# Head product of three layers on 32x64 tiles in four banks, summed by VectorE, in a Fourier-layer and transformer kernel

## The chip, the cores and the metric

The kernel runs on the 8 cores of one Trainium2 chip, each with 8 of the 64 images. A core has TensorE (matrix product into the eight banks of PSUM), VectorE, ScalarE, GpSimd, and SyncE, which issues the transfers. The metric is the device time of the slowest core in microseconds. All times of single operations are from one profiled execution, on its slowest core, core 4.

## The reference

A Fourier neural operator with four layers turns each 64x64 image into a 64x64 array; two transformer blocks on this array (64 tokens of width 64 for each image) follow. Cut to what matters:

```python
def fourier_layer(x, fw_i):
    x_ft = jnp.fft.rfft2(x, s=(M, N), norm='ortho')
    lo = jnp.einsum('bixy,ioxy->boxy', x_ft[:, :, :M1, :M2], w_lo)
    hi = jnp.einsum('bixy,ioxy->boxy', x_ft[:, :, -M1:, :M2], w_hi)
    ...
    return jnp.fft.irfft2(out_ft, s=(M, N), norm='ortho')

# token block: 32 channels, layers i = 0..3
h = conv1x1([x, grid], p_w, p_b)
h = h + conv1x1(relu(conv1x1(fourier_layer(h, fw[i]), w1[i]) + b1[i]), w2[i]) + b2[i]
out = q2 @ relu(q1 @ h + q1_b) + q2_b          # the head, 4 middle channels
# then: attention with decay, two experts of 8, causal attention, two experts of 8
```

The residual sum is linear, so the head's first product is the sum over the layers of (q1 w2[i]) r_i, where r_i is layer i's relu. The kernel adds it up layer by layer. This sum is what the change is about.

## The kernel before

All orders are written out by hand: each engine has its own program, and semaphores join them. In a layer the work goes through these steps, all on TensorE with ScalarE and VectorE between them:

- **d product** (L691): forward transform along x of the last layer's spectrum; ScalarE and VectorE copy it out.
- **lift** (L546): product with w2 on 32x32 tiles, six parts (three groups g, two halves a); VectorE adds each group to the running spectrum and the two engines place it in a block diagonal.
- **mode mixing** (L577): nine groups on 128x64 tiles, products copied out in turn by ScalarE and VectorE.
- **transposes** (L587), combined by ScalarE and VectorE into `y_spectrum`.
- **W1 product** (L599), four parts; ScalarE rounds each to float16 (`y_split_h`), VectorE keeps the rest (`y_split_l`).
- **T product** (L616), inverse transform along x, four per layer, copied as `t_h` (ScalarE) and `t_l` (VectorE).
- **U product** (L640), inverse along y, eight units n per layer, each in two banks; ScalarE takes the relu as `r_h`, VectorE the rest `r_l`.
- **G product** (L656), forward along y of unit n - 1; GpSimd or VectorE split it.

The head's product is `q_product` (L678): weights `t.q` (128 rows, 128 columns: 4 middle channels by 32 values of y), moving operand `r`, 512 columns. A unit n is two pairs by three float16 steps by two row halves, 12 matmuls on 64x128 tiles, one bank for each y half. For layers 0 to 2 it is kept back a layer: all units of `r` stay in SBUF, and the next layer's order takes the product in half units (`fill`) where TensorE would wait. At layer 3 it follows each U product. GpSimd makes the weights (`q_split`) and, for layers 1 and 2, adds the sums that ScalarE copies out of the two banks to `head_acc` (`head_share`).

```python
if l > 0:
    fill(2)                 # then 3 d products, lift
fill(LIFT_FILL)             # 1; then mixing and transposes
if l > 0:
    fill(2)                 # then 4 W1 parts
fill(5)                     # then T product 0
fill(6)                     # then the loop over n
```

In PSUM three pairs of banks, T, U and G, and two single ones, Q0 and Q1, keep their roles in all layers, but for odd U units in Q0 and Q1.

Of the kernel before, what the change touches and what calls it, by code (L numbers as in the profile page):

```python
# [9 lines left out]
BH, BQ = 2, 4  # L10
KX, KY = 2 * M, M
K4, KXI = 4, 6
# [3 lines left out]
OP, O2, KYP = 16, 2, 16  # L16
COLS = B * S
# [34 lines left out]
        "w2_c": (32, L * C), "q1_t": (32, MID), "odd_even": (32, 128), "own_pair": (32, OP), "eye": (128, Y32), "q2s": (128, 1), "q2b": (128, 1)}  # L52
# [22 lines left out]
def dft_constants():  # L75
# [25 lines left out]
    inv_y = np.zeros((OP // O4, O2, KYP, 2, 2, O2, Y32))  # L101
    fwd_y = np.zeros((2, O2, Y32, 2, KY, O2))
    for o in range(O2):
        for h in range(2):
            y = slice(h * Y32, (h + 1) * Y32)
# [21 lines left out]
    gl = np.ones((3, 2, MID, Y32))  # L127
    gl[1] = line.reshape(2, 1, Y32)
# [3 lines left out]
    out["eye"] = Q_SCALE * np.tile(np.eye(Y32), (O4, 1))  # L132
    out["odd_even"] = np.tile(np.repeat(np.eye(O2), Y32, axis=1), (OP, 2))
# [33 lines left out]
def allocate(nc, ctx, d):  # L167
# [19 lines left out]
    t.q_sum = t.d[:].rearrange("p g n -> p (g n)")[:, 0:2 * COLS].rearrange("p (h n) -> p h n", h=2)  # L187
# [7 lines left out]
    t.q = [sb(f"q_{i}", [128, 2, OP, MID, Y32], f16) for i in "hl"]  # L195
    t.q_full = sb("q_full", [128, OP, MID, Y32])
    t.acc = sb("head_acc", [128, 2, COLS])
    t.g0 = sb("image_y_spectrum", [128, BQ, 2, KY])
# [17 lines left out]
    area, used = flat(t.s_bd), [0]  # L216
    t.rope_a, t.rope_b, t.q_t, t.k_t, t.att, t.v = view(GT), view(GT), view(GT, 64), view(GT, 64), view(GT), view(GT // 2)
# [18 lines left out]
def build_program(nc, d, out):  # L236
    f32 = mybir.dt.float32
    ALU, ACT, X_AXIS = mybir.AluOpType, mybir.ActivationFunctionType, mybir.AxisListType.X
    with ExitStack() as ctx:
# [3 lines left out]
        T, U, G = (ctx.enter_context(nc.psum_tensor("bank_" + n, [128, 2 * COLS], f32)) for n in "tug")  # L243
        Q0, Q1 = (ctx.enter_context(nc.psum_tensor("bank_" + n, [128, COLS], f32)) for n in ("q0", "q1"))
        (T0, T1), (U0, U1), (G0, G1) = ((x[:, 0:COLS], x[:, COLS:2 * COLS]) for x in (T, U, G))
        LEFT, RIGHT, LIFTED = (T0, T1, U0), (G0, G1, U1), (G, U, T)
        MIX = (RIGHT, LEFT, RIGHT)
        TB, UB, GB, QB = (T0, T1), (U0, U1), (G0, G1), (Q0[:], Q1[:])
        FULL = ((0, 1, 4, 6, 7), (0, 1, 2, 3))
        HID_BANKS, Y_BANKS = (T0, T1, U0), (U1, G0, G1, Q1)  # L250
        UNITS = L * OG
        SUMS = 5
# [10 lines left out]
        q_step, q_rdy = sem("q_full_step"), sem("q_split")  # L263
# [27 lines left out]
        def w1_out(q):  # L291

            return (T, U, G)[q % 3][:].rearrange("p (j n) -> p j n", j=JP)[:, :, 0:C * KY // JP].rearrange("p j (o n) -> p o j n", o=C)
# [1085 lines left out]
```

## Time and profile before

| | us |
|---|---|
| runs shown | 271.55 and 294.46 (median 283.0) |
| the profiled execution, its own time | 273.25 |
| its span, slowest core (core 4) | 271.4 |
| spans of the other cores | 267.9 to 270.1 |
| granted clock, mean of a core | 0.974 (core 4) to 0.995 |

A profiled execution's span runs from the first to the last instruction; its own time is what the metric counts. Core 4's chain of waits goes through TensorE in the four layers (up to about 217 us); in the token blocks behind them VectorE, ScalarE and GpSimd take turns with it.

### The profile page before, as it was taken

How to read it: one execution, taken by the hardware profiler on the slowest of the kernel's cores; microseconds unless marked ns; L12 is line 12 of the kernel's file. 1: busy time of each engine (PE TensorE's matmuls, PEld its weight loads, DVE VectorE, ACT ScalarE, POOL GpSimd, SP SyncE). 2: the span in 40 equal slices, each digit the busy share in tenths (PEclk: the TensorE clock that was granted, in tenths of full speed). 3: DMA queues.
4: the chain of work that ended last, by engine and by line, in shares of the span. 5: the costliest groups of instructions: out<-in, count | busy, mean ns of one | idle time of the engine just before them, and what ended most of it. 6: DMA issues, size and time to landing. Idle time of an engine off the chain costs nothing.

```text
span 271.4 us, 8171 instructions; the slowest of 8 cores (267.9 to 271.4 us)
## 1 busy us (share of the span) xinstructions
PE 256.1 (94%) x3583; PEld 173.2 (64%) x3583; DVE 149.2 (55%) x358; ACT 117.1 (43%) x225; POOL 112.1 (41%) x95
## 2 busy tenths in 40 slices
PE   8899999999999999999999999999999998899892
PEld 4698645557987565788865657987444355465561
DVE  6244328755343477363318754443466467878684
ACT  2253228744342677253238754442444350651230
POOL 6000393630695366009314640599930023272312
PEclk9999669999999999999999999999999979999999
DMA  6999800000460000001600000000000000000000
GB/s 122 302 259 384 274 23 2 4 2 2 123 230 2 2 2 2 2 2 41 270 0 4 4 2 2 2 4 2 0 2 2 0 0 2 0 2 1 0 0 19
DMA packets 3368, 14.27 MB, mean 53 GB/s; under 512 B 905, under 2 KB 1094, under 8 KB 3206
## 3 DMA queue, kind: packets, MB, share of 16 engines
q1 hardware_dynamic: 3248, 13.67, 15.9%
q8 instruction: 28, 0.46, 0.7%
q10 hardware_dynamic: 86, 0.09, 0.2%
q14 instruction: 6, 0.05, 0.1%
HBM read 13.63 MB, written 0.13 MB: 51 GB/s over the span
## 4 chain that ended last, share of the span: by engine, by line
PE 84%; DVE 7%; ACT 3%; DMA 3%; issue 1%; POOL 1%; ACTq 0%; DVEq 0%
PE bank_q L678 15%; PE bank_u L640 8%; PE bank_q L640 6%; PE bank_g L577 6%; PE bank_g L656 5%; PE bank_q L481 5%; PE bank_t L616 5%; PE bank_u L577 4%; PE bank_t L577 3%; DMA pack_rows<-in_rows 3%; PE bank_t L691 2%; PE bank_t L599 2%; PE bank_g L640 2%; ACT s_block_diagonal L901 2%; PE bank_g L846 2%; DVE r_l L1062 1%
## 5 line engine op out<-in xcount | busy, mean ns | idle before, releaser
L356 POOL TENSOR_TENSOR q_full<-pack_rest,q_w_spread 128x2048 f32<-128x2048 f32 x4 | 14.9, 3718 | 52.6 <-ACT q_w_spread L915 26.6
L1062 DVE SCALAR_TENSOR_TENSOR r_l<-bank_u,r_h 128x512 f16<-128x512 f32 x32 | 20.6, 686 | 25.0 <-ACT r_h L929 25.0
L678 PE MATMUL bank_q<-r_h,q_h 64*128 64x512 f16 x128 | 30.2, 378 | 0.0
L678 PE MATMUL bank_q<-r_h,q_l 64*128 64x512 f16 x128 | 30.1, 376 | 0.0
L678 PE MATMUL bank_q<-r_l,q_h 64*128 64x512 f16 x128 | 30.1, 376 | 0.0
L999 DVE TENSOR_TENSOR t_l<-bank_t,t_h 128x1024 f16<-128x1024 f32 x16 | 19.6, 1225 | 17.7 <-ACT t_h L886 16.4
L481 PE MATMUL bank_q<-zeros 128*128 128x512 f16 x79 | 25.5, 456 | 0.9 <-DVE zeros L988 0.9
L929 ACT ACTIVATE r_h<-bank_u 128x512 f16<-128x512 f32 x32 | 17.4, 595 | 20.6 <-PE bank_u L640 20.6
L886 ACT ACTIVATE t_h<-bank_t 128x1024 f16<-128x1024 f32 x16 | 16.5, 1029 | 13.5 <-PE bank_t L616 13.5
L656 PEld LDWEIGHTS bank_g<-pack_half,r_h 128*128 128x128 f16 x384 | 15.8, 96 | 7.4 <-issue 3.8
L431 POOL TENSOR_TENSOR s_block_diagonal<-s_block_diagonal,minus_half 128x2 f32<-128x2 f32 x8 | 5.6, 696 | 33.8 <-DVE s_block_diagonal L1110 33.8
L656 PE MATMUL bank_g<-pack_half,r_l 128*128 128x48 f16 x192 | 17.5, 183 | 1.7 <-DVE r_l L1062 1.3
L656 PE MATMUL bank_g<-pack_half,r_h 128*128 128x48 f16 x384 | 18.7, 184 | 0.2
L368 POOL TENSOR_TENSOR gs_l<-mode_products,gs_h 128x384 f16<-128x384 f32 x18 | 18.0, 1000 | 1.4
L1062 DVE SCALAR_TENSOR_TENSOR r_l<-bank_q,r_h 128x512 f16<-128x512 f32 x24 | 15.4, 685 | 4.0 <-ACT r_h L929 4.0
L577 PE MATMUL bank_g<-mode_weights,s_block_diagonal 128*64 128x64 f32 x256 | 16.2, 279 | 1.4 <-ACT s_block_diagonal L901 1.4
L577 PEld LDWEIGHTS bank_g<-mode_weights,s_block_diagonal 128*64 128x64 f32 x256 | 15.3, 208 | 3.2 <-ACT s_block_diagonal L901 3.2
L640 PE MATMUL bank_u<-t_h,pack_half 32*128 32x512 f16 x128 | 17.1, 386 | 0.0
L901 ACT ACTIVATE s_block_diagonal<-s_spectrum 32x384 f32<-32x384 f32 x24 | 12.9, 537 | 9.6 <-DVE s_spectrum L1017 5.9
L366 POOL CAST gs_h<-mode_products 128x384 f16<-128x384 f32 x18 | 9.1, 504 | 19.0 <-ACT mode_products L939 19.0
L656 PEld LDWEIGHTS bank_g<-pack_half,r_l 128*128 128x128 f16 x192 | 15.0, 96 | 2.3 <-DVE r_l L1062 2.3
L361 POOL TENSOR_TENSOR q_l<-q_full,q_h 128x2048 f16<-128x2048 f32 x4 | 16.3, 4072 | 0.3
(273 smaller groups left out, 595.2 us busy)
## 6 DMA issues: line engine op xcount, KB each, us to landing
mode_weights<-in_w_modes SPq DMA_DIRECT2D x12, 768.0 KB, 13.5
mode_weights<-in_split SPq DMA_DIRECT2D x1, 2024.0 KB, 8.3
pack_rest<-in_rest SPq DMA_DIRECT2D x1, 559.5 KB, 14.5
head_acc<-in_x_head SPq DMA_DIRECT2D x4, 128.0 KB, 12.4
pack_half<-in_half SPq DMA_DIRECT2D x1, 312.0 KB, 14.9
pack_token<-in_token SPq DMA_DIRECT2D x1, 298.0 KB, 19.3
pack_fwd<-in_fwd SPq DMA_DIRECT2D x1, 160.0 KB, 2.8
pack_first<-in_first SPq DMA_DIRECT2D x1, 134.0 KB, 3.0
```

Source lines behind the costliest of these rows:

```text
L361: P.tensor_tensor(t.q[1][:, l % 2], t.q_full[:], t.q[0][:, l % 2], ALU.subtract).then_inc(q_rdy, 1)
L368: P.tensor_tensor(y_spectrum(t, 1, n), t.g_full[n % 2], y_spectrum(t, 0, n), ALU.subtract).then_inc(gp_low, 1)
L481: mm(bank, t.zeros[:].broadcast_to((128, 128)), t.zeros[:].broadcast_to((128, COLS)), start=True, stop=True)
L577: last = mm(o[:, :, j], t.s_bd[:, g, j, :, 2 * x3 + p], t.modes[l % 2][:, g, j, 2 * x3 + p], start=True, stop=True)
L640: last = mm(u_banks(l, n)[i], c["inv_y_" + b][own, 128 * k:128 * k + 128], t.t1[a][own, n // 2 % 2, k], start=(step == 0), stop=(step == 5))
L656: last = mm(o, t.r[a][:, n, i, 128 * q:128 * q + 128], c["fwd_y_" + b], start=(a == 0 and b == "h"), stop=(a == 1))
L678: last = mm(QB[h], t.q[b][half, l % 2, 2 * n + i].rearrange("p m y -> p (m y)"), t.r[a][half, n, i], start=(first and i == 0 and step == 0 ...
L886: A(t.t1[0][:, n % 2].rearrange("p k (b x) -> p k b x", x=S), T[:].rearrange("p (b k x) -> p k b x", k=2, x=S), cp).then_inc(t_high, 1)
L901: A(placed(t, g, k), spread(t, g, k), cp).then_inc(bd_act, 1)
L929: A(t.r[0][:, n, h], u_banks(l, n)[h], ACT.Relu).then_inc(r_high, 1)
L999: V.tensor_tensor(t.t1[1][:, n % 2].rearrange("p k (b x) -> p k b x", x=S), T[:].rearrange("p (b k x) -> p k b x", k=2, x=S), t.t1[0][:, n ...
L1062: V.scalar_tensor_tensor(t.r[1][:, n, h], u_banks(l, n)[h], 0.0, t.r[0][:, n, h], ALU.max, ALU.subtract).then_inc(r_low, 1)
```

## The change

The layout of y in `r` changes from two halves of 32 to four quarters of 16, so that a block of 32 partitions holds one quarter of y for two channels. The head's product of layers 0 to 2 then has a contraction of 32 rows and 64 columns of weights: 24 matmuls for a unit, on eight tiles (four quarters, each into its own bank; the two pairs of a unit into the two halves of its partitions). The sums are held apart by pair until the end.

- Four banks are needed for the sums, so the eight banks are four pairs a to d, which change roles in each layer (`ROLES`): T, even U, G, odd U. The sums of layer l - 1 stand in the odd-U and G pairs of layer l.
- Lift, mixing, transposes and W1 now share two pairs: the lift's order is by group, its third group waits for the first one's addition, W1's parts 2 and 3 wait for the splits of 0 and 1.
- `fill` takes whole units: 2, 1, 1, then 1 in the middle of W1, 1, 2. In layer 0 the fillers are still empty matmuls, the same in number.
- VectorE adds the four banks into `head_sums` (`head_sum_out`): two sums ahead of the loop over n, one each after the relus of n = 0 and 1. U unit 1, the first two G products, and at layer 3 the first head product wait for them.
- Layer 3 keeps 64x128 tiles and 12 matmuls (`q_product_last`), with its weights in the block diagonal's place.
- GpSimd adds no shares per layer; once, after it has split the token weights, it folds the two pairs' halves together and adds them to `head_acc` (`head_fold`), nine operations. Its weight splits have 1024 columns for 2048, twice for layer 3.
- The small product of the token block (`wvo`) moves from behind the T product into the transposes.

```diff
+        ROLES = [(0, 1, 2, 3), (3, 2, 0, 1), (1, 0, 3, 2), (2, 3, 1, 0)]
+        def q_banks(l):
+            return odd_banks(l + 1) + g_banks(l + 1)
...
-                def head_share(l):
+                def head_fold():
+                    pool.wait_ge(q_out, YQ * (L - 1))
+                    pool.wait_ge(s_add, L * KYG)
                     for h in range(2):
-                        pool.wait_ge(q_out, 2 * (l - 1) + h + 1)
-                        pool.wait_ge(acc_rdy, 2 * l)
-                        P.tensor_tensor(t.acc[:, h], t.acc[:, h], t.q_sum[:, h], ALU.add).then_inc(acc_rdy, 1)
+                        P.tensor_copy(t.crossed[0:64, h], t.sums[64:128, 2 * h]).then_inc(fold_step, 1)
+                        P.tensor_copy(t.crossed[64:128, h], t.sums[0:64, 2 * h + 1]).then_inc(fold_step, 1)
+                    pool.wait_ge(acc_rdy, 2)
+                    for h in range(2):
+                        P.tensor_tensor(t.acc[0:64, h], t.acc[0:64, h], t.sums[0:64, 2 * h], ALU.add).then_inc(fold_step, 1)
+                        P.tensor_tensor(t.acc[64:128, h], t.acc[64:128, h], t.sums[64:128, 2 * h + 1], ALU.add).then_inc(fold_step, 1)
+                    pool.wait_ge(fold_step, 8)
+                    P.tensor_tensor(t.acc[:], t.acc[:], t.crossed, ALU.add).then_inc(acc_rdy, 1)
...
+                    if g == 2:
+                        pe.wait_ge(s_add, l * KYG + 1)
...
-                    for g, a in ((0, 0), (1, 0), (0, 1), (2, 0), (1, 1), (2, 1)):
+                    for g, a in ((0, 0), (0, 1), (1, 0), (1, 1), (2, 0), (2, 1)):
...
-                    if q == 3:
-                        pe.wait_ge(y_low, l * PAIRS + 1)
+                    if q >= 2:
+                        pe.wait_ge(y_low, l * PAIRS + q - 1)
...
+                    elif l > 0:
+                        pe.wait_ge(q_out, YQ * (l - 1) + 3 + n)      # g_product, n = 0, 1
...
+                    for step, (a, b) in enumerate(((0, 0), (0, 1), (1, 0))):      # q_product
+                        for y in range(YQ):
+                            own = slice(32 * y, 32 * y + 32)
+                            for i in range(2):
+                                last = mm(q_banks(l)[y][64 * i:64 * i + 64], t.q[b][own, l % 2, 2 * n + i].rearrange("p m y -> p (m y)"), t.r[a][own, n, i],
+                                          start=(n == 0 and step == 0), stop=(n == OG - 1 and step == 2))
...
+                def q_product_last(n):
+                    if n == 0:
+                        pe.wait_ge(q_rdy, 2 * L + 2)
+                        pe.wait_ge(q_out, YQ * (L - 1))
...
-                    fill(LIFT_FILL)
+                    fill(1, 1)
...
-                    if l > 0:
-                        fill(2)
+                    fill(1)
                     for q in range(PAIRS):
+                        if q == 2:
+                            fill(1)
                         w1_mix(l, q)
-                    fill(5)
+                    fill(1, 5)
...
-                    fill(6)
+                    fill(2, 6)
...
+                    def head_sum_out(y):
+                        dve.wait_ge(q_ps, l * OG)
+                        if l == 1:
+                            V.tensor_copy(t.sums[:, y], q_banks(0)[y]).then_inc(q_out, 1)
+                        else:
+                            dve.wait_ge(q_out, YQ * (l - 2) + y + 1)
+                            V.tensor_tensor(t.sums[:, y], t.sums[:, y], q_banks(l - 1)[y], ALU.add).then_inc(q_out, 1)
+                    if l > 0:
+                        head_sum_out(0)
+                        head_sum_out(1)
                     for n in range(OG + 1):
...
+                        if l > 0 and n < 2:
+                            head_sum_out(2 + n)
                         if n % 2 == 0 and n // 2 + 1 < OG // 2:
                             t_low_part(l, n // 2 + 1)
```

TensorE in layer 1, from the lift to the mode mixing, in the kernel before; the number behind a bank's name is the half unit's y half.

```order
322 L546 MATMUL bank_g<-d_spectrum,pack_rest 32x96
323 L549 MATMUL bank_g<-pack_rows 32x96
324 L546 MATMUL bank_g<-d_spectrum,pack_rest 32x96 x7
325 L546 MATMUL bank_u<-d_spectrum,pack_rest 32x96 x8
326 L546 MATMUL bank_g<-d_spectrum,pack_rest 32x96 x8
327 L546 MATMUL bank_t<-d_spectrum,pack_rest 32x96 x8
328 L546 MATMUL bank_u<-d_spectrum,pack_rest 32x96 x8
329 L546 MATMUL bank_t<-d_spectrum,pack_rest 32x96 x8
330 L678 MATMUL bank_q0<-r_h,q_h 128x512
331 L678 MATMUL bank_q1<-r_h,q_h 128x512
```

The same place in the changed kernel.

```order
279 L612 MATMUL banks_d<-d_spectrum,pack_rest 32x96
280 L615 MATMUL banks_d<-pack_rows 32x96
281 L612 MATMUL banks_d<-d_spectrum,pack_rest 32x96 x15
282 L612 MATMUL banks_c<-d_spectrum,pack_rest 32x96 x16
283 L612 MATMUL banks_d<-d_spectrum,pack_rest 32x96 x16
284 L749 MATMUL banks_b<-r_h,q_h 64x512 x4
285 L749 MATMUL banks_a<-r_h,q_h 64x512 x4
286 L749 MATMUL banks_b<-r_h,q_l 64x512 x4
287 L749 MATMUL banks_a<-r_h,q_l 64x512 x4
288 L749 MATMUL banks_b<-r_l,q_h 64x512 x4
289 L749 MATMUL banks_a<-r_l,q_h 64x512 x4
```

The two halves of each lift group now follow one another, and a filler is 24 matmuls of 64 rows of output, in four banks.

VectorE in layer 3, from the last split of W1 into the loop over n, in the kernel before.

```order
-L1045 TENSOR_TENSOR y_split_l<-bank_t,y_split_h 128x32x12
-L999 TENSOR_TENSOR t1_l<-bank_t,t1_h 128x1024
-L1052 CAST wvo_h<-bank_g 128x64
-L1054 MEMSET ties0 128x48
-L1054 MEMSET ties1 128x48
-L1054 MEMSET ties2 128x48
-L1057 TENSOR_TENSOR wvo_l<-bank_g,wvo_h 64x64
-L1062 SCALAR_TENSOR_TENSOR r_l<-bank_u,r_h 128x512 x2
-L999 TENSOR_TENSOR t1_l<-bank_t,t1_h 128x1024
-L1062 SCALAR_TENSOR_TENSOR r_l<-bank_g,r_h 128x512 x2
-L1062 SCALAR_TENSOR_TENSOR r_l<-bank_u,r_h 128x512 x2
```

The same place in the changed kernel.

```order
134 L1127 TENSOR_TENSOR y_split_l<-banks_d,y_split_h 128x32x12
135 L1075 TENSOR_TENSOR t1_l<-banks_c,t1_h 128x1024
136 L1139 TENSOR_TENSOR head_sums<-head_sums,banks_a 128x512 x2
137 L1148 SCALAR_TENSOR_TENSOR r_l<-banks_d,r_h 128x512 x2
138 L1139 TENSOR_TENSOR head_sums<-head_sums,banks_b 128x512
139 L1075 TENSOR_TENSOR t1_l<-banks_c,t1_h 128x1024
140 L1148 SCALAR_TENSOR_TENSOR r_l<-banks_a,r_h 128x512 x2
141 L1139 TENSOR_TENSOR head_sums<-head_sums,banks_b 128x512
142 L1148 SCALAR_TENSOR_TENSOR r_l<-banks_d,r_h 128x512 x2
```

Four additions of 512 columns stand among the first relus; the fourth comes behind both relus of n = 1. The `wvo` operations went ahead of W1's splits.

## Rows read from the trace of the kernel before

**Rows 1.** The page: engines busy, and the granted clock in 40 slices.

```profile
PE 256.1 (94%) x3583; PEld 173.2 (64%) x3583; DVE 149.2 (55%) x358; ACT 117.1 (43%) x225; POOL 112.1 (41%) x95
...
PEclk9999669999999999999999999999999979999999
```

**Rows 2.** The page: the chain that ended last, by engine and by line.

```profile
PE 84%; DVE 7%; ACT 3%; DMA 3%; issue 1%; POOL 1%; ACTq 0%; DVEq 0%
PE bank_q L678 15%; PE bank_u L640 8%; PE bank_q L640 6%; PE bank_g L577 6%; PE bank_g L656 5%; PE bank_q L481 5%; PE bank_t L616 5%; PE bank_u L577 4%; PE bank_t L577 3%; DMA pack_rows<-in_rows 3%; PE bank_t L691 2%; PE bank_t L599 2%; PE bank_g L640 2%; ACT s_block_diagonal L901 2%; PE bank_g L846 2%; DVE r_l L1062 1%
```

**Rows 3.** The chain in order, layer 1: start us, us, what.

```profile
64.68 0.57 DVE s_spectrum L1017
...
66.42 2.04 PE bank_g L577 x32
...
72.10 1.83 PE bank_g L577 x32
...
81.76 3.23 PE bank_q L678 x30
...
85.78 3.88 PE bank_q L678 x35
89.66 1.40 PE bank_u L640 x12
...
96.12 0.71 PE bank_g L656 x24
```

**Rows 4.** The chain in order, layer 3.

```profile
195.69 1.40 PE bank_q L678 x12
...
199.26 1.29 PE bank_q L678 x12
```

**Rows 5.** VectorE's groups: busy us, mean ns, idle before.

```profile
L1062 DVE SCALAR_TENSOR_TENSOR r_l<-bank_u,r_h 128x512 f16<-128x512 f32 x32 | 20.6, 686 | 25.0 <-ACT r_h L929 25.0
L999 DVE TENSOR_TENSOR t_l<-bank_t,t_h 128x1024 f16<-128x1024 f32 x16 | 19.6, 1225 | 17.7 <-ACT t_h L886 16.4
```

**Rows 6.** Timelines of VectorE and ScalarE, layer 1, and ScalarE's t_h in layer 3.

```profile
56.97 1.29 DVE L1062 SCALAR_TENSOR_TENSOR r_l<-bank_q,r_h 128x512 f16<-128x512 f32 x2 [0.82 <-ACT r_h L929]
...
77.26 0.62 DVE L1035 TENSOR_TENSOR y_spectrum<-y_spectrum,bank_u 128x192 f32<-128x192 f32 x2
...
82.45 0.56 DVE L1045 TENSOR_TENSOR y_split_l<-bank_t,y_split_h 128x384 f16<-128x384 f32 x1 [0.34 <-ACT y_split_h L912]
86.88 1.23 DVE L999 TENSOR_TENSOR t_l<-bank_t,t_h 128x1024 f16<-128x1024 f32 x1 [3.87 <-ACT t_h L886]
...
81.03 0.49 ACT L912 ACTIVATE y_split_h<-bank_g 128x384 f16<-128x384 f32 x1 [0.40 <-PE bank_g L599]
81.92 0.49 ACT L912 ACTIVATE y_split_h<-bank_t 128x384 f16<-128x384 f32 x1 [0.40 <-PE bank_t L599]
85.82 1.02 ACT L886 ACTIVATE t_h<-bank_t 128x1024 f16<-128x1024 f32 x1 [3.41 <-PE bank_t L616]
...
188.05 1.02 ACT L886 ACTIVATE t_h<-bank_t 128x1024 f16<-128x1024 f32 x1 [3.41 <-PE bank_t L616]
```

**Rows 7.** TensorE's timeline, layer 1: lift, and the T product's first.

```profile
64.33 0.50 PE L546 MATMUL bank_t<-d_spectrum,pack_rest 32*32 32x96 f32 x15
...
64.98 0.40 PE L546 MATMUL bank_t<-d_spectrum,pack_rest 32*32 32x96 f32 x16
...
84.78 0.27 PE L616 MATMUL bank_t<-pack_half,y_split_h 64*128 64x128 f16 x2
```

**Rows 8.** Stretches: us, busy of PE, PEld, DVE, ACT, POOL, PEclk, DMA share, GB/s.

```profile
216.50:220.00 3.50, 2.45 (x21) 2.11 (x20) 2.54 (x11) 2.90 (x6) 0.00 (x0) 0.99 0.00 0
220.00:223.40 3.40, 3.40 (x11) 1.62 (x10) 2.07 (x12) 0.43 (x2) 1.40 (x2) 0.50 0.00 0
```

**Rows 9.** GpSimd's timeline, layer 3.

```profile
178.38 4.08 POOL L361 TENSOR_TENSOR q_l<-q_full,q_h 128x2048 f16<-128x2048 f32 x1
...
196.90 2.12 POOL L425 TENSOR_TENSOR b2hl<-mode_weights,b2hl 1x1024 f16<-1x1024 f32 x1
```

More of the change, by code:

```diff
@@ L16 @@
 OP, O2, KYP = 16, 2, 16
+YQ, Y16 = 4, 16
 COLS = B * S
@@ L583, in to_channels @@
                         products_copied(pe, l, g * KX3 + x3)
[L585 removed]
+                    if g < 2:
+                        products_copied(pe, l, GROUPS - 4 + 2 * k + g)
+                    else:
+                        pe.wait_ge(y_re, l * KYG + k + 1)
+                    if l == L - 1 and (g, k) == (1, 1):
+                        pe.wait_ge(ld_token, 16)
+                        mm(turned(l, g, k)[:, 384:384 + D], c["wv1_l"], c["wo1"], start=True, stop=True).then_inc(wvo_ps, 1)
                     for x3 in range(KX3):
[L587 removed]
+                        last = tr(turned(l, g, k)[:, 128 * x3:128 * x3 + 128], t.p[:, g, x3, 128 * k:128 * k + 128], c["ident"])
                     last.then_inc(y_ps[k], 1)
@@ L673, in q_product @@
+                def q_product_last(n):
+                    at = 2 * ((L - 1) * OG + n)
+                    if n == 0:
+                        pe.wait_ge(q_rdy, 2 * L + 2)
+                        pe.wait_ge(q_out, YQ * (L - 1))
+                    pe.wait_ge(r_high if n == OG - 1 else r_low, at + 2)
+                    for i in range(2):
                         for step, (a, b) in enumerate(((0, 0), (0, 1), (1, 0))):
-                            if last_unit and a == 1:
-                                pe.wait_ge(r_low, 2 * (l * OG + n) + i + 1)
+                            if n == OG - 1 and a == 1:
+                                pe.wait_ge(r_low, at + i + 1)
@@ L676, in q_product @@
                             for h in range(2):
                                 half = slice(64 * h, 64 * h + 64)
-                                last = mm(QB[h], t.q[b][half, l % 2, 2 * n + i].rearrange("p m y -> p (m y)"), t.r[a][half, n, i],
-                                          start=(first and i == 0 and step == 0), stop=(final and i == 1 and step == 2))
-                    if 1 in pairs:
-                        last.then_inc(q_ps, 1)
+                                last = mm(QB[h], t.q_last[b][half, 2 * n + i].rearrange("p h m y -> p (h m y)"), t.r[a][half, n, i],
+                                          start=(n + i + step == 0), stop=(n == OG - 1 and i == 1 and step == 2))
@@ L683, in d_product @@
+                    last.then_inc(q_ps, 1)
                 def d_product(l, g):
@@ L695, in _, with fill @@
                 for l in range(L):
-                    share = iter([(n, h) for n in range(OG) for h in range(2)])
-                    def fill(count):
-                        for _ in range(count):
+                    share = iter(range(OG))
+                    def fill(count, first=0):
+                        for _ in range(count if l > 0 else first):
                             if l > 0:
-                                n, h = next(share)
-                                q_product(l - 1, n, (h,))
+                                q_product(l - 1, next(share))
                             else:
-                                keep_warm(WARM_FILL)
+                                keep_warm(WARM_FILL, START_Q[1])
                     if l > 0:
```

271 lines of the change are left out of this document (146 added, 125 removed).

## The prediction

> **What bounds the kernel now.** The page comes first: TensorE is busy 94% of the 271.4 us span, at full granted clock nearly everywhere [rows 1]. The chain that ended last says the same: 84% of it is TensorE, and its largest line is L678, the head's product, with 15% [rows 2]. Next the chain in order of time through layers 1 and 3: where L678 stands, what stands around it, and that no other engine appears between the mode mixing and the end of the layer [rows 3, 4]. So time taken out of TensorE there is gained only where nothing else is late next. That is the whole question here, since most of these products are fillers: they stand where TensorE would otherwise wait for ScalarE and VectorE. The ends of those hidden waits I read from the timelines of the two engines [rows 6].
>
> **The product itself.** One unit of the head's product is 12 matmuls on 64x128 tiles, two at a time: 30 of them take 3.23 us [rows 3], 0.108 us each, so a unit is 1.29 us and the 24 units of layers 0 to 2 are 31.0 us. Now a unit is 24 matmuls on 32x64 tiles, eight at a time if the array lets them: three rounds of 512 columns, each as long as a pair of before, 0.216 us, so 0.65 us. On TensorE alone that removes 24 x 0.65 = 15.5 us. The trace has no 32x64 tile. Its nearest row is the lift on 32x32 tiles: 16 float32 matmuls in 0.40 us, of which a single one lasts some 0.24 [rows 7], so 16 start within 0.16 us, weights included: several row and column tiles with different moving data run together. The other bound is the mode mixing on 128x64 tiles, 32 matmuls of 64 float32 columns in 1.83 us [rows 3], 0.057 us each: at that pace a unit is 24 x 0.057 = 1.37 us. I take 0.65, by the lift, which tiles both ways.
>
> The rows show no 64-column float16 weight load. The Trainium skill has a rule against this change: TensorEngine Tiling (Array Packing), Restrictions and Gotchas, has column tiling exclude the fast weight load. By the Trainium skill's TensorE: Matmul & The Clock Gate, LDWEIGHTS, a load of 64 columns is then about 53 ns, and eight one after another would be 427 ns a round, an estimate; by it nothing of the 15.5 us is left. The lift's rows speak against loads that queue so.
>
> **Layers 1 and 2, step by step, on layer 1's clock.**
> Two units ahead of the d products stay 1.3 us where there were two half units before: no change.
> Lift: each output pair now gets both halves in turn, so each second half waits for the first; in the trace such a dependent part starts 0.15 us after the other's end (64.83 to 64.98, rows 7). The third part waits besides for the first sum out. The first VectorE addition comes 0.36 us earlier (64.3 for 64.68, rows 3), but TensorE ends its six parts at 65.9 and its filler, 0.65, at 66.57, where the mixing started at 66.42 [rows 3]: **0.15 late**. Four mixing banks for six cost nothing: a group takes 0.91 us, its copy about 0.4.
> To the W1 product: VectorE's last combination ended at 77.88 [rows 6], now 78.03. The filler there shrinks from 1.29 to 0.65 and ends before that; W1 starts at 78.05, where it started about 78.2, when the filler ended.
> W1: its four parts come 0.89 us apart (81.03 to 81.92, rows 6). A filler of 0.65 now stands in their middle, and the array changes its tiling twice, 0.1 each (12 matmuls of L678 take 1.40 us behind another tiling, 1.29 behind their own, rows 4). The last part ends at 81.92 - 0.15 + 0.85 = 82.62; ScalarE's 0.49 and VectorE's 0.56 follow, so the T product can start at 83.77. It started at 84.78 [rows 7]: **1.0 us gained** of the 3.23 us of fillers there, since one filler of 0.65 and a bare wait take their place.
> T to U: t_h ended at 86.84 [rows 6] and now ends at 85.84. Two units replace 3.88 us of fillers. TensorE is ready for U at about 86.0 and needs t_l after 0.86 us of it; t_l ends at 85.88 + 1.23 = 87.11 [rows 5]. A 0.3 us wait, and U runs as if begun at 86.3, for 89.6 before: 3.3 us ahead.
> VectorE's four sums: here the gain is given back. Each is 512 float32 columns; L1062 has 512 in 0.686 us [rows 5], and two in a row take 1.29. From t_h on VectorE has, in its order, t_l 1.23, two sums 1.3, two r_l 1.3, a sum 0.65, t_l 1.23, two r_l 1.3, a sum 0.65: 7.65 us without a gap. The first G product waits for the third sum, the second for the fourth, at 85.88 + 7.65 = 93.5. It began at 96.12 [rows 3]. **Net gain 2.6 us, less 0.1 for tiling changes: 2.5 in each of the two layers, 5.0 in all.** The rest of the loop stays TensorE's.
>
> **Layer 3.** The same VectorE row stands before its first head product, which writes banks that hold layer 2's sums. It can't start before t_h + 7.65. t_h ends at 188.05 + 1.02 - 1.0 = 188.07 there [rows 6], so this product starts at 195.8; before, it started at 195.69 [rows 4]. The filler time saved in this layer becomes one idle stretch of TensorE, from about 192.1 to 195.8: **0.1 us lost**, nothing gained.
> That idle stretch may cost clock. The page has one like it: from 216.5 to 220 TensorE was busy 2.45 of 3.5 us, and the next 3.4 us were granted 0.50, that is 1.2 GHz [rows 8]. 3.7 us of idleness is emptier. At half clock 3.4 us of bound work cost up to 1.7 us; none if it stays at 2.4 GHz. I take **1.3 us**, as part of the fall may lie inside the wait.
>
> **Layer 0.** No head product, but the same lift and W1 order without fillers: the lift costs about 0.3 us, and the third W1 part waits for the first one's split (0.49 + 0.56 and the latencies against 0.89 us of cover), 0.4 us. **0.7 us lost.**
>
> **GpSimd, hidden.** The splits halve (a 2048-column subtraction is 4.08 us, rows 9), two head additions of 2.5 us go. The last weights take two halves, as before in sum; they are due at 195.8 and ready near 178. After the token weights, which ended at 199.02 [rows 9], comes the fold: 4 copies of 512 columns (0.6), 4 additions (1.27) and one of 1024 (2.5) are 10 us, from about 195 to 205.5. It is due at the end of the products, near 213: some 7 us of cover; without it the tail would wait. ScalarE loses four copies of 0.59, off the path.
>
> **The sum.** The profiled execution took 273.25 us for its span of 271.4. 273.25 - 5.0 + 0.1 + 1.3 + 0.7 = **270.4 us**. The two runs shown were 271.55 and 294.46, with a median of 283.0; 270.4 stands to the first and to the profiled one.
>
> **Rivals.**
> *The whole saving arrives*, 15.5 us, 258 us: would need the fillers to have covered nothing. Against it is t_l, which ended at 88.1 [rows 6], 2.3 us behind the T product. A smaller form is likelier: VectorE's sums run in much less than 0.65 us, and the clock holds. Four sums at half price are 1.3 us less per layer in three layers, with the clock 5.2 us: 265.
> *The fillers are not shorter*: 32x64 tiles go at the mixing's 0.057 us. Then fillers ahead of T are 6 x 1.37 = 8.2 us for 6.5, T comes about 2.4 us later with the tiling changes, and layer 3's first head product starts at t_h + 7.65 = 199.2, 3.5 us late. Layers 1 and 2 lose 1.1 each, layer 0 0.7, the clock 1.3: 7.7 in all, **281 us, slower**. It decides from 0.05 us per matmul on. For it: eight tiles writing four banks at once are in no row. Against it: rows 7. The Trainium skill's rule on the weight load would act in this way.
> *Gain and losses cancel*: 2.5 per layer becomes 1 if VectorE's additions from PSUM take 0.9 us each with the waits between, or the clock falls in layer 0 too, as in the slices at 0.6 of the page: 273 to 277.
>
> **Chances.** The forecast, 267.8 to 273: 0.5. The smaller fast form with the whole saving: 0.25. Cancelling, 273 to 278.7: 0.13. Slow tiles: 0.12. About 2% is what a measurement of this kernel tells from no change: 267.8 and 278.7. Some of the fast form falls within it, hardly any of the forecast beyond it: faster 0.28, within 0.59, slower 0.13. The range reaches from 263.5 (fast form with 1.5 us to spare) to 279, leaving out the whole saving and the slow tiles.
>
> **What would show it.** In the changed profile: units of 0.65 us; the T product about 1 us after the last filler with a short wait for y_l; four sums of 0.6 to 0.7 us; in layer 3 one TensorE wait of 3 to 4 us for VectorE's sum, and the granted clock after it; the fold done before the last product. Wrong would be units near 1.3 us, or sums off the path.

## The result, and the profile after

The changed kernel took 281.72 us (median of 11 runs, 276.52 the lowest), the kernel before 273.58 (median of 10). All ratios here leave out executions in which the cores of one die ran longer at a lower clock, or that were far above the fastest, so they are not the quotient of the medians (1.030 here). The ratio is 1.0201, 95% interval 1.0125 to 1.0276: slower, where about 1% faster was forecast; whether by more than 2% stays open. One execution took 719.69 us, with most of TensorE's 512-column matmuls 2.5 to 2.8 times as long at a granted clock of 1.00; its trace says nothing of the change. All rows of after come from a later profiled execution of the same kernel: 279.51 us, spans 270.6 to 277.7.

The page answers to [rows 1] and [rows 2] with less TensorE and a worse clock:

```profile
PE 251.2 (90%) x3871; PEld 165.4 (60%) x3871; DVE 156.4 (56%) x370; ACT 115.5 (42%) x221; POOL 103.8 (37%) x103
...
PEclk9777959999999999979999999999869997799999
...
PE 79%; DVE 10%; ACT 3%; DMA 3%; issue 2%; POOL 1%; ACTq 0%; DVEq 0%
```

The kernel's time is that of its slowest core, so the cores come next (span, mean granted clock; three of the eight, with the slowest):

```profile
core 0: 270.6 us, clock 0.958
core 1: 277.7 us, clock 0.938
core 2: 272.1 us, clock 0.961
```

A table by stage shows where the time went. A layer runs from its first spectrum product (L691 before, L778 after) to the next layer's, the tail from the first product of the output stage on; the times are starts in TensorE's timeline of each core. Each field is the mean of eight cores, and in brackets the mean time granted 0.50. Such a stretch at 1.2 GHz instead of 2.4 is called a fall below.

| | layer 0 | layer 1 | layer 2 | layer 3 | tail | mean span | slowest over mean |
|---|---|---|---|---|---|---|---|
| before | 57.6 (2.6) | 51.1 (0) | 51.1 (0) | 55.3 (0) | 53.9 (5.2) | 269.0 | 2.5 |
| after | 60.4 (6.4) | 49.0 (1.7) | 49.4 (2.6) | 59.7 (7.7) | 54.3 (6.4) | 272.7 | 5.0 |

Layers 1 and 2 gained: on every core without a fall of the clock they take 48.9 us (48.85 to 48.94) for 51.1. Layer 3 lost 4.15 us on most cores; layer 0 took 65.2 us on the slowest, 7.6 over the mean of before. On the slowest core of each (core 4 before, core 1 after) the differences are +5.1, -2.3, -1.6, +4.2 and +0.9, in sum the +6.3 between the two profiled executions.

**The product is as short as forecast.** TensorE's timeline, layer 1, one whole unit; the rows of the second bank pair, left out, start 0.01 later:

```profile
82.55 0.11 PEld L749 LDWEIGHTS banks_b<-r_h,q_h 32*64 32x64 f16 x4 [0.17 <-issue]
...
82.56 0.41 PE L749 MATMUL banks_b<-r_h,q_h 32*64 32x512 f16 x4
...
82.80 0.38 PE L749 MATMUL banks_b<-r_h,q_l 32*64 32x512 f16 x4
...
83.01 0.38 PE L749 MATMUL banks_b<-r_l,q_h 32*64 32x512 f16 x4
```

Eight matmuls start within 0.02 us, and a round follows the last by 0.21 to 0.24. The first round's eight weight loads (PEld; four of them shown) start within 0.02 us as well and take 0.10 each: they do not queue.

**Layer 1 is now a chain through three engines.** The chain in order, core 1, to be held against [rows 3]; the layer began at 65.16, and at 60.08 there:

```profile
89.50 0.84 PE banks_d L694 x24
...
91.77 1.60 PE banks_c L716 x12
93.37 0.59 ACT r_h L1005
...
93.98 1.29 DVE r_l L1148 x2
95.27 0.61 DVE head_sums L1136
...
95.93 0.78 PE banks_a L735 x24
...
98.88 0.75 PE banks_a L735 x24
```

Before, only TensorE stood between the mode mixing and the layer's end. Now VectorE's sum at L1136 releases the first G product. The second, at 33.7 us into the layer (98.88), had been at 36.0 (96.12, [rows 3]).

**Layer 3 holds the wait and the fall.** Its chain, answering to [rows 4], and the stretches, answering to [rows 8] (after the length: busy time of PE, PEld, DVE, ACT and POOL, then the granted clock, DMA share and GB/s):

```profile
180.00 0.36 PE banks_d L660 x2
...
190.64 1.60 PE banks_d L716 x12
...
194.14 0.59 DVE head_sums L1139
194.74 0.82 DVE t_l L1075
...
195.79 1.28 DVE r_l L1148 x2
197.07 0.61 DVE head_sums L1139
...
197.76 1.86 PE banks_b L766 x12
199.63 2.67 PE banks_d L716 x11
```

```profile
194.30:197.70 3.40, 0.07 (x2) 0.00 (x0) 3.36 (x5) 1.09 (x2) 3.25 (x3) 1.00 0.00 0
198.70:202.10 3.40, 3.40 (x18) 0.76 (x14) 0.00 (x0) 0.00 (x0) 3.26 (x3) 0.50 0.02 5
202.10:205.50 3.40, 3.40 (x36) 2.03 (x36) 2.00 (x3) 2.11 (x3) 3.15 (x5) 0.50 0.00 0
```

TensorE stands for 3.4 us until VectorE's fourth sum is out. Then, fully busy, it is granted 1.2 GHz for 6.8 us: the matmuls at L716 that take 1.40 at 2.4 GHz take 2.67 here. Behind this wait the fall is 6.83 us on seven cores and 10.24 on core 0; core 0's other 3.41 us in layer 3 begin 6.4 us into the layer, at the lift.

GpSimd's fold ends at 212.24, long before the last head product does (221.95), as forecast (first and last of its nine rows):

```profile
201.86 0.61 POOL L431 COPY d_spectrum<-head_sums 64x512 f32<-64x512 f32 x1
...
209.89 2.35 POOL L438 TENSOR_TENSOR head_acc<-head_acc,d_spectrum 128x1024 f32<-128x1024 f32 x1
```

### The profile page after: what moved, and what is told of

Same layout as the page of the kernel before. It is cut to its first block, busy times and chain, and to the rows that moved or that the text cites. A ratio compares the mean times of both kernels' runs of the same rounds, so it can differ in the third digit from the quotient of the medians.

```text
span 717.9 us, 8759 instructions; the slowest of 8 cores (527.2 to 717.9 us)
## 1 busy us (share of the span) xinstructions
PE 704.5 (98%) x3871; PEld 387.2 (54%) x3871; DVE 156.6 (22%) x370; ACT 120.1 (17%) x221; POOL 103.6 (14%) x103
## 4 chain that ended last, share of the span: by engine, by line
PE 98%; issue 1%; DVE 0%; ACT 0%; DVEq 0%
PE banks_b L544 6%; PE banks_c L716 6%; PE banks_b L716 6%; PE banks_a L716 5%; PE banks_b L766 5%; PE banks_d L716 5%; PE banks_d L544 3%; PE banks_b L749 3%; PE banks_a L749 3%; PE banks_c L749 3%; PE banks_b L645 2%; PE banks_c L645 2%; PE banks_a L645 2%; PE banks_d L645 2%; PE banks_a L735 2%; PE banks_c L735 2%
## 5 line engine op out<-in xcount | busy, mean ns | idle before, releaser
L544 PE MATMUL banks_b<-zeros 128*128 128x512 f16 x54 | 47.5, 1110 | 0.0
L766 PE MATMUL banks_b<-r_h,s_block_diagonal 64*128 64x512 f16 x64 | 30.8, 1056 | 2.7 <-issue 2.7
L716 PE MATMUL banks_c<-t_h,pack_half 32*128 32x512 f16 x64 | 26.9, 1072 | 0.0
L716 PE MATMUL banks_b<-t_h,pack_half 32*128 32x512 f16 x64 | 26.7, 1060 | 0.0
L716 PE MATMUL banks_a<-t_h,pack_half 32*128 32x512 f16 x64 | 26.7, 1050 | 0.0
L716 PE MATMUL banks_d<-t_h,pack_half 32*128 32x512 f16 x64 | 26.4, 1043 | 0.0
L544 PE MATMUL banks_d<-zeros 128*128 128x512 f16 x25 | 21.2, 1054 | 0.9 <-DVE zeros L1064 0.9
L766 PE MATMUL banks_b<-r_l,s_block_diagonal 64*128 64x512 f16 x32 | 19.4, 1114 | 0.0
L749 PE MATMUL banks_a<-r_l,q_h 32*64 32x512 f16 x64 | 19.0, 1122 | 0.0
L749 PE MATMUL banks_b<-r_l,q_h 32*64 32x512 f16 x64 | 18.8, 1112 | 0.0
L766 PEld LDWEIGHTS banks_b<-r_h,s_block_diagonal 64*128 64x128 f16 x64 | 7.8, 180 | 19.5 <-issue 19.5
```

Of the source, the lines that this page charges most:

```text
L544: mm(bank, t.zeros[:].broadcast_to((128, 128)), t.zeros[:].broadcast_to((128, COLS)), start=True, stop=True)
L716: last = mm(u_banks(l, n)[i], c["inv_y_" + b][own, 128 * k:128 * k + 128], t.t1[a][own, n // 2 % 2, k], start=(step == 0), stop=(step == 5))
L749: last = mm(q_banks(l)[y][64 * i:64 * i + 64], t.q[b][own, l % 2, 2 * n + i].rearrange("p m y -> p (m y)"), t.r[a][own, n, i], start=(n == ...
L766: last = mm(QB[h], t.q_last[b][half, 2 * n + i].rearrange("p h m y -> p (h m y)"), t.r[a][half, n, i], start=(n + i + step == 0), stop=(n ...
```

## The experiments

"Full clock" below means cores whose stage shows no stretch at 0.50. Every ratio is to executions of the kernel before on the same chip.

### What are small tiles worth, and is the result stable?

The changed kernel again, unedited.

> The changed kernel once more, for a trace at an ordinary clock. Clock theory: units of 0.65 us as predicted, core spans of 265 to 267 us where the granted clock is above 0.97, and several stretches of 3.4 us or more at 0.50 in layers 1 to 3, most of them behind a wait of TensorE; ratio to before 1.01 to 1.03. Tile theory: units near 1.3 us, and the time is lost at full clock. Order theory: units of 0.65 us, but the waits for VectorE's sums, the lift and W1 are together over 15 us at full clock.

278.60 us (median of 4), ratio 1.0221 (0.9997 to 1.0445). The result comes again, with an interval that just reaches no change; its profile is the one read above. Units of 0.65 us and falls behind a wait are as the clock theory had them, but no core reached its 265 to 267 us or a mean clock above 0.97.

The kernel before with half of each head unit left out (second of the three products, and half of the third), so that units are as short as the small ones with nothing else changed:

```diff
+                            if l < L - 1 and (step == 1 or (step == 2 and i == 0)):
+                                continue
```

> The kernel before with three of six rounds of each unit of layers 0 to 2 left out (the second float16 step of both pairs and the third of the first pair), so that its fillers are as short as the changed kernel's, while the banks, the lift's order and ScalarE's copies of the sums stay. It computes less of the head's product. Clock theory: shorter fillers alone lower the granted clock (mean under 0.97) and the kernel gains less than 5 us, ratio 0.98 to 1.01. Order theory: the clock holds and 9 to 12 us are gained, ratio 0.955 to 0.967, since only the bank and sum orders cost.

269.86 us, ratio 0.9695 (0.9478 to 0.9913). Layers 1 and 2 take 47.35 us at full clock, layer 3 51.70: 3.8 and 3.6 less than before. That is what shorter units alone give, though 8 units a layer got 0.65 shorter, 5.2 us in all. The change got 2.25 of the 3.8 in layers 1 and 2, and none in layer 3. The ratio lies between the ranges of both theories, and shorter fillers alone bring falls to layers 1 to 3, with banks and orders as before: 1.7 to 3.4 us in the mean.

The changed kernel with three rounds of zero weights added to each unit, which brings it back to 1.3 us:

```diff
+                        for _ in range(3 if step == 1 else 0):
+                            for y in range(YQ):
+                                own = slice(32 * y, 32 * y + 32)
+                                for i in range(2):
+                                    mm(q_banks(l)[y][64 * i:64 * i + 64], t.zeros[own].broadcast_to((32, 64)), t.zeros[own].broadcast_to((32, COLS)), start=False, stop=False)
```

> The changed kernel with three rounds of multiplications by zero added to each unit of layers 0 to 2, on the same tiles, so that a unit takes TensorE as long as before (1.3 us). Clock theory: TensorE waits less, the granted clock returns to 0.98 or more, and the kernel is no slower than the changed one although 15.5 us of matmuls came in: ratio to before 0.995 to 1.015. Order theory: every round costs where it isn't under a wait, at least 5 us more than the changed kernel: ratio above 1.03.

294.92 us, spans of 281.4 to 293.9; no ratio came of it. Layer 1 takes at least 53.18 us at full clock (53.18 to 54.17 on six cores), 4.3 more than in the changed kernel and 2.1 more than before. So small tiles are not what is slow: the change's other parts cost 2.1 us a layer, and the shorter units pay them back twice.

### Layer 3: the wait or the clock?

The changed kernel with 14 empty matmuls (3.24 us in the timeline) in the wait:

```diff
+                        pe.wait_ge(r_low, at + 2)
+                        keep_warm(14, even_banks(L - 1)[0])
```

> The changed kernel with 14 empty matmuls of 512 columns (3.0 us at full clock) in layer 3, behind U unit 1, where TensorE waits for VectorE's fourth sum. Clock theory: the fall of the clock behind that wait goes, 1 to 2 us are gained on the changed kernel, ratio to before 1.005 to 1.02; the other falls stay. Order theory: nothing changes, as the matmuls lie inside the wait: equal to the changed kernel within 0.3 us.

276.09 us, ratio 1.0161 (0.9965 to 1.0358). The first head product comes no earlier (34.24 us into the layer on most cores of both kernels), but behind it the clock holds on all eight cores; the 3.41 us at half clock that five cores still have in layer 3 begin 6.4 to 7.2 us into it, at the lift. Layer 3 takes 56.19 us at full clock, against 59.46 in the changed kernel. So of the 4.15 us lost there, 3.27 are the clock's and 0.88 the order's.

Then the wait itself was shortened: in layer 3, VectorE adds all four sums ahead of its loop.

```diff
-                        head_sum_out(0)
-                        head_sum_out(1)
+                        for y in range(YQ if l == L - 1 else 2):
+                            head_sum_out(y)
...
-                        if l > 0 and n < 2:
+                        if 0 < l < L - 1 and n < 2:
```

> The changed kernel, but in layer 3 VectorE adds all four sums before the loop over n, so the sums of the last two banks stand ahead of both r_low. Gap theory (layer 3's loss of 4.15 us against the kernel before is the 3.40 us wait ahead of the first head product and the half clock behind it): VectorE's queue up to the last sum is then t_low 1.3 and four sums of 0.65, 3.8 us behind t_high instead of about 6.5, and the wait falls to about 1.2 us, while the r_low chain moves later by 1.3 us and costs TensorE about that much between the two G products. Layer 3 54.5 to 56 us with no or one clock fall, against 59.5; all in all 2 to 4 us less than the changed kernel, ratio to before 1.00 to 1.015. Clock theory (the clock falls whatever stands in layer 3, since the unit of small tiles is light): the wait is shorter, the half clock stays at 6.8 us or more, layer 3 57 to 58 us, ratio 1.01 to 1.02. Tile theory (products of small tiles run slower than the counted rows): no change, layer 3 59 us.

272.38 us (10 runs), ratio 0.9999 (0.9953 to 1.0046). Layer 3 takes 53.7 to 54.3 us. The chain of core 5:

```profile
185.59 2.47 DVE head_sums L1139 x4
188.06 1.21 DVE r_l L1148 x2
...
189.41 1.47 PE banks_b L766 x12
190.88 1.40 PE banks_d L716 x12
```

The product at L766 follows r_l, and L716 behind it takes its 1.40. TensorE's wait there is 0.90 us for 3.4, and no core has a fall behind it. This one move in VectorE's queue is worth 5.7 us of layer 3, 2.5 by the earlier product and the rest by the clock, and turns the changed kernel from 2% slower into no change.

### Layer 0: whose falls are these?

The changed kernel with four more empty matmuls in layer 0's waits, around the lift and W1:

```diff
-                    fill(1, 1)
+                    fill(1, 2)
...
-                            fill(1)
+                            fill(1, 2)
+                        if q == 3 and l == 0:
+                            fill(0, 1)
```

> The changed kernel with more empty matmuls in layer 0's waits: two instead of one before W1's third part, two instead of one behind the lift, and one before W1's last part. Clock theory (the time is that of the slowest of eight cores, and it is slowest because layer 0's new waits let its clock fall for 3.4 to 17 us): the falls of layer 0 go down to those of the kernel before (mean 2.6 us at half clock), the slowest core's layer 0 to 58 to 60 us instead of 62 to 65, the time 2 to 4 us lower, ratio to before 1.00 to 1.015. Order theory (W1's later parts wait on splits, the clock falls are the start's own): layer 0 stays at 57.4 at full clock and up to 65 on the slowest core, ratio 1.02. If the empty matmuls themselves get in the way, layer 0 at full clock grows from 57.35 by up to 0.5 us.

(None stood before W1's third part; the expectation speaks of one.) 274.01 us, ratio 1.0076 (1.0042 to 1.0109). Layer 0 has 2.6 us at half clock in the mean, as before, for 6.4, and takes 60.6 us on its slowest core, for 65.2. Not all of the 65.2 was W1's: on that core 10.2 of the 17.1 us at half clock begin at 11.0 and 24.6, ahead of W1's first part (31.5).

The kernel before with nothing but the change's two orders:

```diff
+                    if g == 2:
+                        pe.wait_ge(s_add, l * KYG + 1)
...
-                    for g, a in ((0, 0), (1, 0), (0, 1), (2, 0), (1, 1), (2, 1)):
+                    for g, a in ((0, 0), (0, 1), (1, 0), (1, 1), (2, 0), (2, 1)):
...
-                    if q == 3:
+                    if q >= 2:
...
-                        pe.wait_ge(y_low, l * PAIRS + 1)
+                        pe.wait_ge(y_low, l * PAIRS + q - 1)
```

> The kernel before with nothing of the head's product changed, only the change's two orders taken over: the lift's groups 0, 0, 1, 1, 2, 2 with the third group waiting for the first addition, and W1's third and fourth parts waiting for the splits of pair 0 and 1. Order theory (these two orders make the loss in layer 0): layer 0 at full clock 57.3 us instead of 56.6, with mean half clock of 5 to 8 us on the cores instead of 2.6; layers 1 and 2 51.1 to 51.5, layer 3 55.3 to 56; time 2 to 6 us over the kernel before, ratio 1.01 to 1.02. Head theory (layer 0's falls come from what the changed head does there, or from chance): layer 0 as in the kernel before, 56.6 to 60.1 us, ratio 1.00.

285.97 us, ratio 1.0462 (1.0364 to 1.056). Layer 1 takes 52.24 us at full clock, 1.13 more than before, and layers 1 to 3, which had no fall, now have 2.1 to 4.3 us at half clock in the mean; layer 0 has 5.5. The orders cost more than was expected of them in any theory.

The same without W1's waits (only the first two pieces of that diff):

> The kernel before with the change's lift order and the third group's wait for the first addition, and W1's parts as before. It splits the 1.13 us a layer that both orders together cost in the kernel before (52.24 against 51.11). Sum theory (the two add up: mix 0.56 later, W1's end another 0.55 later): layers 1 and 2 at 51.65 to 51.7, layer 0 at full clock 57.0. Cover theory (the later lift is caught up in a wait before W1): layers 1 and 2 at 51.1 to 51.3. Lift-all theory: 52.2. Time 2 to 6 us over before if the clock falls of the other kernel with both orders come back (mean half clock of 3 to 6 us a layer, which the kernel before does not have in layers 1 to 3), ratio 1.01 to 1.03; without falls 1.005 to 1.01.

277.12 us, ratio 1.0186 (1.0129 to 1.0242); layers 1 and 2 at 51.67, layer 0 with 2.6 us at half clock, layers 1 to 3 with 1.3 to 3.0 where the kernel before has none. So the lift's order costs 0.56 us a layer, and W1's waits on top of it 0.57; they were not run alone. Layer 0's added falls go with W1's waits. Its mean time at half clock is 2.1 to 2.6 us in the three kernels without them (before, half units, this one), 5.5 to 7.7 in the seven profiled with them and the change's empty matmuls or before's (10.2 with the zero rounds), and 1.3 and 2.6 in the two with more empty matmuls. Where the falls stand says the same. Ones that begin after W1's first part has begun are on seven cores of the changed kernel and on four to six of eight in the other kernels with the waits and no added empty matmuls, on two in the kernel before, and on none in this one, with half units, or with more empty matmuls. Falls ahead of W1 come in all of them.

What the lift's 0.56 are, TensorE's timeline of the changed kernel shows (core 0, layer 1), against 0.15 us from [rows 7]:

```profile
60.52 0.40 PE L612 MATMUL banks_d<-d_spectrum,pack_rest 32*32 32x96 f32 x16
...
61.32 0.40 PE L612 MATMUL banks_d<-d_spectrum,pack_rest 32*32 32x96 f32 x16 [0.29 <-PE banks_d L612]
```

So the first halves of groups 0 and 1 were put ahead of their second halves, all waits kept:

```diff
-                    for g, a in ((0, 0), (0, 1), (1, 0), (1, 1), (2, 0), (2, 1)):
+                    for g, a in ((0, 0), (1, 0), (0, 1), (1, 1), (2, 0), (2, 1)):
```

> The changed kernel with the lift's parts in the order 0, 1, 0, 1, 2, 2 (first halves of groups 0 and 1 ahead of their second halves) instead of 0, 0, 1, 1, 2, 2; all waits stay. In the changed kernel each second half directly follows its own first half and waits until that has drained: mix starts 6.93 us after the layer's first product, against 6.34 in the kernel before. Drain theory (the 0.59 us are these drains): mix starts at 6.4 to 6.5, every layer gains 0.4 to 0.5, 1.6 to 2.0 us in all, layers 1 and 2 at 48.4. Addition theory (the third group's wait for the first addition makes them): mix starts at 6.9 or later, the layers stay at 48.86, since the first addition then comes later. Layer 3 and the clock falls as in the changed kernel; ratio to before 1.010 to 1.02.

279.57 us, ratio 1.0272 (1.0201 to 1.0344); layer 2 takes 48.99 to 49.07 us at full clock, for 48.86. The two drains are gone, and another wait is there instead (core 3, third group):

```profile
62.61 0.40 PE L612 MATMUL banks_d<-d_spectrum,pack_rest 32*32 32x96 f32 x16 [0.38 <-DVE s_spectrum L1090]
```

The addition theory holds: the third group can't start before group 0 is added, and the drains of groups 0 and 1 only filled that time.

### Taking the sums off VectorE

The changed kernel with the sums of the last two banks copied out by ScalarE and added by GpSimd (the same terms added in another order); VectorE keeps two sums, ahead of its loop.

```diff
+                        for h in range(2):
+                            A(t.sums[:, 2 + h] if l == 1 else t.copies[:, h], q_banks(l - 1)[2 + h], cp).then_inc(q_cp, 1)
...
+                        P.tensor_tensor(t.sums[:, 2 + h], t.sums[:, 2 + h], t.copies[:, h], ALU.add).then_inc(q_shr, 1)
...
-                        if l > 0 and n < 2:
-                            head_sum_out(2 + n)
```

> The changed kernel, but the sums of the last two banks are copied out by ScalarE (straight into the sums for layer 1, into a buffer of their own for layers 2 and 3, which GpSimd adds up), so VectorE adds two sums a layer instead of four and none between its r_low. The result is the same sum in another order. Gap theory (layers 1 to 3 are set by VectorE's queue between t_high and the second G product, 7.65 us of which two sums lie between r_low): layers 1 and 2 lose 1.3 us each, to about 47.6 us, layer 3's wait before its first head product goes from 3.40 to under 1 us and its clock falls go: 54.5 to 56 us. In all 5 to 7 us less than the changed kernel, ratio to before 0.98 to 1.00. Tile theory: layers 1 and 2 stay at 48.9, as the products' own length sets them. Clock theory alone (only falls matter): layers 1 and 2 stay, layer 3 gains 3 us, ratio 1.00 to 1.01. Against all: ScalarE's copies of about 0.6 us each stand ahead of its other work and GpSimd's additions of 2 to 3 us delay its tables; then layer 3's end waits for the fold instead.

271.56 us, ratio 0.9933 (0.988 to 0.9987). Layers 1 and 2 take 48.32 to 48.40 us at full clock, some 0.5 less, not 1.3; layer 3 52.73. Layer 0 still has 6.0 us at half clock in the mean, and 66.3 us on the slowest core. The chain of core 2, layer 1:

```profile
85.73 1.55 PE banks_c L725 x12
87.29 0.78 PE banks_d L703 x24
88.06 1.40 PE banks_b L725 x12
89.46 0.71 PE banks_a L744 x24
```

No other engine stands between the products: TensorE's own work is the next bound, some 0.5 us behind VectorE's queue. That is why less came in layers 1 and 2 than the queue gave back.

The same with the lift interleaved:

> The kernel with ScalarE's copies of the last two sums, and the lift's parts in the order 0, 1, 0, 1, 2, 2. Drain theory: layers 1 and 2 at 47.9 instead of 48.32, layer 3 at full clock 52.3 instead of 52.73, layer 0 0.4 less; in all 1.6 to 2.0 us less than with the copies alone, ratio to before 0.985 to 0.99. Addition theory: no change, ratio 0.993.

271.33 us, ratio 0.9949 (0.9903 to 0.9996), layer 1 at 48.53 us: no gain again.

And that with layer 0's extra empty matmuls:

> The same with layer 0's empty matmuls too (two before W1's third part, two behind the lift, one before W1's last part). If the clock falls of layer 0 set the slowest core, layer 0's largest value goes from 62 to 66 us to 60 or 61, the cores' spans lie within 4 us of each other and the ratio to before is 0.97 to 0.985. If the slowest core is slow by its start transfers, which the empty matmuls don't touch, the ratio is that of the kernel without them or up to 0.003 above it.

266.64 us (265.69 to 268.56, 6 runs), ratio 0.9798 (0.9752 to 0.9845): faster than both kernels. Page, then the chain around the last head product and GpSimd's last fold operation, all of its slowest core:

```profile
PE 245.7 (93%) x3875; PEld 162.9 (61%) x3875; DVE 152.9 (58%) x364; ACT 118.3 (45%) x227; POOL 108.8 (41%) x107
...
PEclk9997999999999999989999999899999978999998
```

```profile
207.15 2.71 PE banks_b L775 x24
...
209.89 0.43 DVE head_acc L1179
```

```profile
207.12 2.35 POOL L446 TENSOR_TENSOR head_acc<-head_acc,d_spectrum 128x1024 f32<-128x1024 f32 x1
```

Layer 0 has 1.3 us at half clock in the mean, and the slowest core is 2.6 us over the mean. The empty matmuls alone make the step from 0.9949 to 0.9798. GpSimd's fold ends at 209.47, 0.4 us before the last product does: it would be late next.

## Why the prediction was wrong

Its sum by parts was -5.0 for layers 1 and 2, +0.1 and +1.3 in layer 3, +0.7 in layer 0.

- **Unit of 0.65 us: right.** The rounds are 0.21 to 0.24 apart. Rounds are no longer than before, and three rounds more a unit cost 4.3 us a layer. The Trainium skill, TensorEngine Tiling (Array Packing), Restrictions and Gotchas, has column tiling exclude the fast weight load; loads one behind the other, as the prediction's estimate for this rule had them, would have left nothing of the saving. The trace shows no such queue: eight loads start within 0.02 us and take 0.10 each; whether these are fast loads no run here shows.
- **Layers 1 and 2, 2.5 each: right in kind and nearly in size**, 2.25 at full clock. VectorE's row from the end of t_h to the fourth sum takes 7.4 us for 7.65. The mixing starts 0.59 us late (6.93 us into the layer for 6.34) and not 0.15. A second half stands 0.23 to 0.29 behind its first and not 0.15, so the first addition comes 0.12 us earlier than before and not 0.36; the third group waits for it, as the run with the halves interleaved showed, and its second half stands 0.23 behind that. T begins 0.36 us earlier (24.34 us into the layer for 24.70), not 1.0; the shorter VectorE row makes up part of this, so the near hit owes something to luck.
- **Layer 3's wait: right in place, and 0.76 us too small in its effect.** A TensorE wait of 3 to 4 us for VectorE's sum was forecast; it is 3.40. But the product behind it comes 0.86 us later than before, not 0.1: the T product starts 1.15 us later than forecast (24.84 us into the layer for 23.69). 0.44 are the lift's, about 0.2 W1's, and 0.5 come with the token block's small product (L660, 0.36 us on the chain), which the change puts into layer 3's transposes and the prediction left out: T starts at 24.34 in layers 1 and 2. This split is read from the trace; no run moved that product back. A shorter T part and VectorE row give some 0.4 back.
- **The clock after that wait, 1.3 us: the term that was mis-sized.** It costs 3.3. The forecast took [rows 8] and charged one stretch of 3.4 us at 1.2 GHz, partly inside the wait. Behind the wait seven cores show 6.83 us at 0.50 and one 10.24, nearly all of it on bound work: 59.46 - 56.19 = 3.27 us for 6.83. On four cores of the kernel with more empty matmuls in layer 0 the same wait left one stretch of 3.41, and layer 3 took 57.80 to 57.85 there, 1.6 to 1.7 more than 56.19. So the price of one stretch was nearly right; two stretches came on most cores.
- **Layer 0, 0.7 us: right at full clock, missed as a cause of falls.** From the end of the wait for the first mode weights (19.14 us on core 6 before and on core 0 after) to the end of the layer it is 37.42 before and 38.21 after, 0.79 more. But time at half clock rose from 2.6 to 6.4 us in the mean, and to 17.1 on the slowest core. Core 0 had none of it and took 57.35, core 1 took 65.16. Of these 7.8 us, 1.7 are later first transfers (its lift began at 11.13, core 0's at 9.39); the other 6.1 are 0.36 for each us at half clock. The prediction's own term of 0.7 had no fall in it. The prediction named falls in layer 0 only under a rival with chance 0.13, priced with the small changes that made it "cancelling"; the median of 281.7 lies above all of it, and 1.0201 x 273.25 = 278.7 at its upper end.
- **The time is that of the slowest of eight cores.** The forecast added terms on one core. A fall that comes on some cores counts in full: in the two profiled executions the slowest stood 5.0 us over the mean after, 2.5 before.
- **GpSimd hidden: right.**

In short, the gain and its limit were found; what failed is the price of making TensorE wait: 1.3 us was charged behind layer 3's wait, which took 3.3, and nothing for the clock in layer 0, where the mean time at half clock rose by 3.8 us. Shown by experiment: with layer 3's wait cut to 0.9 us the whole 2% is gone (0.9999); with four more empty matmuls in layer 0 some 60% of it is gone (1.0076); the added falls of layer 0 go with W1's waits. The two don't add up, as the time is that of the slowest core. Left open: why single falls of 3.4 us come in layers 1 and 2 on some cores and not on others (they come with shorter fillers alone and with the new lift order alone), and why one execution took 719.69 us.

## What to carry to other kernels

When fillers get shorter, ask first what queue lies behind each wait that they covered, and put work that only frees a buffer (here two sums of 0.65 us) ahead of or outside that queue, or on another engine. Charge a TensorE wait of 3 us and more with what the clock takes behind it, here as much again, and do it for the slowest core; a few empty matmuls in the wait are a cheap try. If bank sharing forces a new order, try the order alone in the old kernel: here it cost 1.13 us a layer at full clock, where the whole change gained 2.25, and 4.6% with the falls that it brought.

## What the runs showed of the hardware

- Eight float16 matmuls on 32x64 tiles, writing four banks at once, start within 0.02 us, and a round of 512 columns takes about 0.22 us, no longer than two on 64x128 tiles ([rows 3]: 0.108 us a matmul).
- After 3.4 us without work TensorE was granted 0.50 for 6.8 us on seven cores and 10.2 on one, nearly all of it while it was fully busy; with 14 empty matmuls in that wait there was no fall behind it on any core.
- Falls came without a long wait too. Two of the changed kernel follow, each with the stretch ahead of it. On core 1 in layer 0, W1's parts with one wait of 0.39 us stand ahead of the fall; on core 5 in layer 2, the lift, with waits of 0.29, 0.23 and 0.23 us. All ten falls in layers 1 and 2 of this kernel begin 5.9 to 7.1 us into the layer, about where the lift ends.

```profile
28.00:34.90 6.90, 6.51 (x76) 5.44 (x75) 3.69 (x11) 2.35 (x5) 0.00 (x0) 0.99 0.79 255
34.90:41.70 6.80, 6.80 (x48) 4.16 (x47) 1.11 (x2) 1.55 (x4) 3.15 (x3) 0.50 0.02 5
...
110.50:113.90 3.40, 2.64 (x116) 1.67 (x112) 1.62 (x5) 1.55 (x3) 0.00 (x0) 1.00 0.00 0
113.90:117.30 3.40, 3.40 (x67) 2.38 (x60) 2.21 (x6) 2.53 (x6) 0.00 (x0) 0.51 0.03 5
```
